# A one-sequence group at each end of a 32-sequence pipeline of scans

### Which function is being tuned?

```python
def _mamba(h, ...):                       # layers 0 and 1; DI = 512 channels, DS = 16 states
    xm, z = split(h @ W_in)
    xm = silu(causal_conv4(xm) + conv_b)
    dtr, Bm, Cm = split(xm @ W_xp, [64, 80])
    dt = softplus(dtr @ W_dt + b_dt)
    # for each position t: hst = hst * exp(dt * A) + (dt * x) * B;  y = sum over s of hst * C
    y = (scan(...) + xm * D_param) * silu(z)
    return y @ W_out

x = x + gate * mamba(layernorm(x) * (1 + scale) + shift)[perm, inv_perm]   # layer 0
x = x + out(silu(film(layernorm(softmax_attention(layernorm(x))))))        # attention
x = x + gate * mamba(layernorm(x) * (1 + scale) + shift)                   # layer 1
x = x + out(silu(film(layernorm(linear_attention(layernorm(x))))))         # linear attention
```

### What was edited?

The groups become 17: the first and the last hold one sequence, the 15 between them two. The tiles of a one-sequence group are half as wide (256 positions), with the same number of instructions. The plan of the segments at both ends is rewritten, and the places of their pieces with it; the segments `even` and `odd` of the middle stay in the plan. The order of the scans is now a list, from which the scan before, and the buffer slot of `dtx` and of the B and C rows in DRAM, are taken (the slot was the layer before). The linear attentions of the last groups can run in lane a too, with buffers of the attention, and the last group's residual stays in `x_b`, with no way through DRAM.

```diff
-NG = B // GB
+SIZES = [1] + [GB] * ((B - 2) // GB) + [1]
+NG = len(SIZES)
+SEQ = [sum(SIZES[:g]) for g in range(NG)]
...
-PLAN = [odd(-1),
-        step((0, 0), [("front0", 1)], [("rest0", 0)], "first"),
-        step((0, 1), [("back0", 0), ("attn_a", 0), ("attn_b", 0), ("front1", 0)],
-             [("mid0", 1), ("rest0", 1), ("mid1", 0)], "second"),
-        odd(1)]
-for _i in range(2, NG - 1):
+LAST = NG - 1
+PLAN = [step(None, [("front0", 0)], [("mid0", 0)], "before"),
+        step((0, 0), [("front0", 1)], [("rest0", 0), ("mid0", 1)], "first"),
+        step((0, 1), [("back0", 0), ("attn_a", 0), ("front1", 0)], [("rest0", 1), ("mid1", 0)], "second"),
+        step((1, 0), [("back0", 1), ("front0", 2)], [("rest1", 0), ("mid0", 2)], "third"),
+        step((0, 2), [("attn_a", 1), ("attn_b", 1), ("front1", 1)],
+             [("rest0", 2), ("back1", 0), ("lin_a", 0), ("mid1", 1)], "fourth"),
+        odd(2)]
+for _i in range(3, LAST):
     PLAN += [even(_i), odd(_i)]
-PLAN += [even(NG - 1),
-         step((1, NG - 2), [("back0", NG - 1), ("attn_a", NG - 1), ("attn_b", NG - 1), ("front1", NG - 1)],
-              [("rest1", NG - 2), ("lin_b", NG - 3)], "last_but_one"),
-         step((1, NG - 1), [], [("back1", NG - 2), ("mid1", NG - 1), ("rest1", NG - 1), ("lin_a", NG - 2),
-                                ("lin_b", NG - 2)], "last"),
-         step(None, [], [("back1", NG - 1), ("lin_a", NG - 1), ("lin_b", NG - 1)], "end")]
+PLAN += [step((0, LAST), [("attn_b", LAST - 1), ("front1", LAST - 1)],
+              [("rest0", LAST), ("back1", LAST - 2), ("mid1", LAST - 1)], "last_but_two"),
+         step((1, LAST - 1), [("back0", LAST), ("attn_a", LAST), ("front1", LAST)],
+              [("rest1", LAST - 1), ("lin_a", LAST - 2), ("lin_b", LAST - 2), ("mid1", LAST)], "last_but_one"),
+         step((1, LAST), [("back1", LAST - 1), ("lin2_a", LAST - 1)], [("rest1", LAST)], "last"),
+         step(None, [("back1", LAST), ("lin2_a", LAST)], [("lin_b", LAST - 1)], "end")]
+ORDER = [p[0] for p in PLAN if p[0]]
...
+def slot(l, g):
+    return ORDER.index((l, g)) % 2
...
                 nc.vector.tensor_tensor_scan(
-                    tile[:, :, :].rearrange("p n t -> p (n t)"),
-                    da[s % (AHEAD + 1)][:, :, :, :].rearrange("p n b s -> p (n b s)"),
-                    z.rearrange("p n t -> p (n t)"), 0.0, ALU.mult, ALU.add).then_inc(pc.next(f"scan{s}"), 1)
+                    line(hw[s % RING], g), line(da[s % (AHEAD + 1)], g), line(z, g), 0.0, ALU.mult, ALU.add).then_inc(pc.next(f"scan{s}"), 1)
...
-            follows = scan_now is not None and scan_then is not None and scan_now[0] != scan_then[0]
+            follows = scan_now is not None and scan_then is not None
```

More of the change, by code:

```diff
@@ L199 @@
 PLACES = {
+    "before": {
+        "front0": {
+            "pe": [-99.9375, -99.875, -99.8125, -99.75, -99.6875, -99.625, -99.5625, -99.5, -99.4375],
+            "act": [-99.9375, -99.875, -99.75, -99.6875, -99.625, -99.5625, -99.5, -99.4375, -99.375,
+                    -99.3125, -99.25],
+            "dve": [-99.91666, -99.83334, -99.75, -99.66666, -99.58334, -99.5, -99.41666, -99.33334, -99.25],
+            "pool": [-99.8, -99.6],
+            "sp": [-99.8, -99.6],
+        },
+        "mid0": {
+            "pe": [-99.375, -99.3125, -99.25, -99.1875, -99.125, -99.0625],
+            "act": [-99.8125, -99.1875, -99.125, -99.0625],
+            "dve": [-99.16666, -99.08334],
+            "pool": [-99.4, -99.2],
+            "sp": [-99.4, -99.2],
+        },
+    },
@@ new lines @@
+            "act": [-33.33333, 0.05, 2.43333, 5.6, 6.6, 9.6, 12.85, 13.43333, 13.76667],
+            "dve": [0.665, 12.732, 13.55333, 13.77667],
+            "pool": [1.3, 13.3, 14.21667, 14.38333],
+            "sp": [-1.96, -1.92],
+        },
+        "mid0": {
+            "pe": [27.63333, 27.96667, 29.63333, 29.96667, 30.63333, 30.96667],
+            "act": [14.6, 29.9475, 30.795, 31.6425],
+            "dve": [31.71667, 32.10333],
+            "pool": [31.86333, 32.17667],
+            "sp": [30.96333, 31.72667],
@@ new lines @@
+        "front1": {
+            "pe": [27.55, 27.8, 28.05, 28.63333, 28.96667, 29.63333, 29.96667, 30.5, 30.7],
+            "act": [26.43333, 26.76667, 27.43333, 27.76667, 28.6, 29.439, 29.778, 30.117, 30.456, 30.795,
+                    31.134],
+            "dve": [25.732, 25.866, 29.4975, 29.665, 29.8325, 30.066, 30.132, 30.198, 30.264],
+            "pool": [26.71667, 26.88333],
+            "sp": [-1.84444, -1.82222],
+        },
+        "rest0": {
+            "pe": [0.8, 1.6, 2.66, 3.8, 5.8, 7.55, 8.7, 8.9],
+            "act": [-33.33333, 0.05, 2.6, 4.6, 5.76667, 6.6, 7.3, 8.5, 8.7],
+            "dve": [0.665, 7.665, 9.11, 9.22],
+            "pool": [5.71667, 8.8, 10.71667, 10.88333],
+            "sp": [-1.88889, -1.86667],
+        },
@@ new lines @@
+        "mid1": {
+            "pe": [30.9, 31.1, 31.538, 31.776, 32.014, 32.252],
+            "act": [10.6, 31.473, 31.812, 32.151],
+            "dve": [31.71667, 32.10333],
+            "pool": [31.86333, 32.17667],
+            "sp": [30.96333, 31.72667],
+        },
+    },
+    "third": {
+        "back0": {
+            "pe": [4.8, 6.8, 9.9, 10.9, 11.1],
+            "act": [-50, 6.6, 8.43333, 8.76667],
+            "dve": [10.665, 11.165, 12.165, 12.55333, 12.77667],
+            "pool": [-66.66666, -33.33333],
+            "sp": [-1.97143, -1.94286],
+        },
+        "front0": {
+            "pe": [18.9, 19.8, 21.8, 22.8, 23.8, 24.8, 25.9, 26.76667, 27.03333],
+            "act": [13.6, 18.6, 20.6, 21.6, 22.6, 24.6, 25.6, 27.6, 28.6, 29.665, 30.23],
+            "dve": [16.165, 16.665, 24.665, 25.165, 25.665, 27.665, 28.165, 28.55333, 28.77667],
+            "pool": [16.71667, 16.88333],
+            "sp": [-1.85714, -1.82857],
+        },
+        "rest1": {
+            "pe": [0.8, 1.9, 3.8, 5.8, 8.8, 10.7, 12.63333, 12.96667],
+            "act": [0.05, 0.6, 2.6, 4.6, 7.3, 9.6, 11.6, 14.43333, 14.76667],
+            "dve": [1.165, 13.165, 15.11, 15.22],
+            "pool": [1.3, 12.8, 14.21667, 14.38333],
+            "sp": [-1.91429, -1.88571],
+        },
+        "mid0": {
+            "pe": [28.8, 29.8, 30.8, 31.5975, 31.895, 32.1925],
+            "act": [15.8, 30.795, 31.36, 31.925],
+            "dve": [31.71667, 32.10333],
+            "pool": [31.86333, 32.17667],
+            "sp": [30.96333, 31.72667],
+        },
+    },
@@ new lines @@
+            "dve": [32.14513, 32.17649, 32.20784, 32.23919, 32.27054, 32.30189, 32.33324, 32.36459,
+                    32.39595],
+            "pool": [32.07222, 32.17667],
+            "sp": [-1.83077, -1.81538],
+        },
+        "rest0": {
+            "pe": [0.8, 3.96667, 4.96667, 7.96667, 8.8, 9.7, 13.96667, 14.13333],
+            "act": [-33.33333, 0.05, 6.6, 7.3, 8.6, 9.43333, 9.76667, 14.43333, 14.6],
+            "dve": [1.665, 13.165, 15.11, 15.22],
+            "pool": [2.3, 13.3, 15.15, 15.25],
+            "sp": [-1.92308, -1.90769],
+        },
@@ new lines @@
+        "back1": {
+            "pe": [15.8, 17.54, 17.78],
+            "act": [15.7, 15.9],
+            "dve": [17.165, 17.665, 18.665, 19.11, 19.22],
+            "pool": [15.35, 15.45],
+            "sp": [-1.89231, -1.87692],
+        },
+        "lin_a": {
+            "pe": [23.8, 24.8, 25.7, 28.63333, 29.8, 31.3476, 31.3714, 31.419, 31.5142, 31.6332, 31.657],
+            "act": [19.43333, 23.3, 24.76667, 25.6, 27.5, 27.7, 29.24739, 29.32109, 29.39478, 29.46848,
+                    29.54217, 29.61587],
+            "dve": [19.665, 21.665, 25.165, 25.665, 26.165, 26.665, 27.165, 27.665, 28.165, 28.665,
+                    31.42405, 31.51811, 31.61216, 31.89433, 31.92568],
+            "pool": [22.3, 31.65444, 31.75889],
+            "sp": [-1.86154, -1.84615],
+        },
@@ new lines @@
+        "mid1": {
+            "pe": [32.3472, 32.371, 32.3948, 32.4186, 32.4424, 32.4662],
+            "act": [29.83696, 32.26891, 32.34261, 32.41631],
+            "dve": [32.4273, 32.45865],
+            "pool": [32.28111, 32.38556],
+            "sp": [30.96333, 31.72667],
+        },
+    },
+    "odd": {
+        "back0": {
+            "pe": [2.767, 3.033, 3.7, 3.9, 4.1],
+            "act": [0.433, 4.3, 4.5, 4.7],
+            "dve": [5.414, 5.498, 5.581, 5.665, 5.749],
+            "pool": [0.367, 5.3],
+            "sp": [-1.467, -1.356],
+        },
+        "attn_a": {
[3 rows of a table added]
+            "act": [6.35, 6.6, 6.85, 8.35, 8.6, 10.433, 10.767, 11.767, 12.656, 12.767, 12.878, 12.989,
+                    13.433, 13.767, 14.6, 15.575, 15.65, 15.8, 15.875, 15.95, 16.025, 16.35, 16.475, 16.6,
+                    16.725, 16.85, 16.975, 17.6, 19.3, 19.7, 19.9],
+            "dve": [5.832, 5.916, 11.414, 11.665, 11.749, 11.832, 11.916, 12.027, 12.055, 12.082, 12.11,
+                    12.137, 12.193, 12.248, 12.275, 12.303, 12.464, 12.598, 12.732, 12.866, 19.11, 19.165,
```

(167 more changed lines are left out.)

764 lines of the change are left out of this document (379 added, 385 removed), and 38 rows, old and new, of the table PLACES.

### What did one profiled run look like?

One profiled execution on the slowest core, in us unless ns is written; L12 is line 12 of the kernel. 1 busy time (PEld: TensorE's weight loads), 2 busy tenths in 40 slices (PEclk: granted clock), 3 DMA queues, 4 the chain that ended last, 5 costly groups with the idle time before them and its releaser, 6 DMA issues.

```text
span 5269.9 us, 54869 instructions
## 1 busy us (share of the span) xinstructions
PE 4424.5 (84%) x16792; PEld 2410.3 (46%) x16792; DVE 4659.3 (88%) x4552; ACT 3297.2 (63%) x5598; POOL 4054.6 (77%) x2840
## 2 busy tenths in 40 slices
PE   5688888888888888988888898888889888888765
PEld 2344445444444544444454454444444444444433
DVE  3885899989999998999999999999999999897573
ACT  3455576666766666676766666666667676665352
POOL 2864887878888787888878788887878788786472
PEclk8778899989999998998989999999999899898777
DMA  5753676667767676776767677676766667675361
GB/s 192 241 193 127 228 250 219 240 220 244 244 232 245 221 241 219 244 245 222 247 215 244 225 249 241 226 254 211 245 235 240 231 235 258 206 242 182 106 227 55
DMA packets 355050, 1164.53 MB, mean 221 GB/s; under 512 B 39347, under 2 KB 79330, under 8 KB 354758
## 3 DMA queue, kind: packets, MB, share of 16 engines
q1 hardware_dynamic: 309388, 1105.98, 61.4%
q10 hardware_dynamic: 45370, 55.04, 3.3%
HBM read 1140.78 MB, written 20.10 MB: 220 GB/s over the span
## 4 chain that ended last, share of the span: by engine, by line
DVE 44%; PE 28%; issue 14%; ACT 7%; DMA 3%; POOL 3%; ACTq 0%; DVEq 0%; POOLq 0%; SPq 0%
DVE hw L1241 23%; DVE ps L1227 11%; PE ps L1483 4%; PE ps L1128 4%; PE ps L900 4%; PE ps L1343 2%; ACT da L1177 2%; PE ps L909 2%; DMA bs<-bc_scratch 2%; PE ps L1510 2%; DVE mx L1603 2%; ACT L776 2%; POOL hw L1259 2%; DVE stats L826 1%; PE ps L1426 1%
## 5 line engine op out<-in xcount | busy, mean ns | idle before, releaser
L1259 POOL TENSOR_TENSOR hw<-hw,cs 128x1024 f32<-128x1024 f32 x1024 | 2414.2, 2358 | 519.4 <-DVE hw L1241 474.5
L1241 DVE TENSOR_TENSOR_SCAN hw<-da,ps 128x1024 f32<-128x1024 f32 x1024 | 2335.4, 2281 | 27.0 <-PE ps L1128 5.5
L1177 ACT ACTIVATE da<-dt,a_neg 128x510 f32<-128x510 f32 x2048 | 1331.0, 711 | 236.4 <-DVE hw L1241 233.9
L1266 POOL TENSOR_TENSOR hw<-hw 128x512 f32<-128x512 f32 x1024 | 1298.5, 1268 | 69.6
L1227 DVE TENSOR_TENSOR ps<-ps,bs 128x1024 f32<-128x1024 f32 x1024 | 1257.0, 1228 | 68.5 <-DMA bs<-bc_scratch 34.3
L1128 PE MATMUL ps<-hw,ident 128*128 128x512 f32 x2048 | 1150.8, 665 | 64.6 <-POOL hw L1266 64.2
L1128 PEld LDWEIGHTS ps<-hw,ident 128*128 128x128 f32 x2048 | 399.7, 211 | 477.3 <-issue 306.3
L900 PE MATMUL ps<-hT,w_in 128*128 128x512 f32 x1024 | 525.2, 644 | 92.0 <-DVE dt L1088 56.5
L1578 ACT ACTIVATE pts<-ps 128x512 f32<-128x512 f32 x512 | 278.6, 592 | 348.7 <-PE ps L1510 348.7
L776 ACT ACT_TABLE_LOAD x345 | 442.6, 1283 | 6.1
L1483 PE MATMUL ps<-k,q 32*128 32x256 f32 x2048 | 353.1, 470 | 93.9 <-DVE mx L1603 80.9
(11 more groups left out here) (180 smaller groups left out, 5283.1 us busy)
## 6 DMA issues: line engine op xcount, KB each, us to landing
bs<-bc_scratch SPq DMA_DIRECT2D x1024, 512.0 KB, 4.9
cs<-bc_scratch SPq DMA_DIRECT2D x1024, 512.0 KB, 3.7
taps<-taps_scratch SPq DMA_DIRECT2D x32, 512.0 KB, 7.0
xhat<-in_x ACTq DMA_DIRECT2D x16, 512.0 KB, 4.0
gate<-gates_scratch ACTq DMA_DIRECT2D x64, 128.0 KB, 5.8
x_b<-in_x ACTq DMA_DIRECT2D x16, 512.0 KB, 10.3
x_scratch<-x_b ACTq DMA_DIRECT2D x16, 512.0 KB, 3.4
x_c<-x_scratch ACTq DMA_DIRECT2D x16, 512.0 KB, 6.2
```

What stands on the lines that cost most here:

```text
L1177: ins = nc.scalar.activation(da[q % (AHEAD + 1)][:, k, :, 1:S], dt_[:, c, :].rearrange("p (b s) -> p b s", b=GB)[:, :, 1:S], ACT.Exp, scal ...
L1241: nc.vector.tensor_tensor_scan(tile[:, :, :].rearrange("p n t -> p (n t)"), da[s % (AHEAD + 1)][:, :, :, :].rearrange("p n b s -> p (n b s)"),
L1259: nc.gpsimd.tensor_tensor(tile[:, :, :], tile[:, :, :], cs[s % C_RING][:, :, :], ALU.mult)\
L1266: nc.gpsimd.tensor_tensor(tile[:, 0, :], tile[:, 0, :], tile[:, 1, :], ALU.add)\
```

### How long did it take before?

| | before |
|---|---|
| time, median of 3 runs (us) | 5254.92 (5250.87 to 5263.99) |
| the profiled execution's own time, and its span (us) | 5271.6, 5269.9 |
| VectorE busy (us) | 4659.3 (88%) |
| TensorE matmul busy (us) | 4424.5 (84%) |
| GpSimd busy (us) | 4054.6 (77%) |
| ScalarE busy (us) | 3297.2 (63%) |
| VectorE busy between 560 and 4700 us | 3917.0 of 4140.0 |
| VectorE busy from 0 to 260 us, from 4900 to 5270 us | 161.5 of 260, 200.8 of 370 |
| data moved | 1164.53 MB, mean 221 GB/s |

### Did it help?

Run time went down by 1.0%.

The changed kernel takes 5211.67 us (median of 5 runs, 5182.33 to 5214.62), the kernel before 5254.92 us (5 runs, 5250.81 to 5273.55). The ratio is 0.990 with a 95% interval of 0.9876 to 0.9925: 43 us less.

What follows compares the result with a forecast made beforehand. At head and tail the kernel was taken as not bound by VectorE's throughput. Head to 630 us, 27 usual scans to 4775 and the tail gave 5210 on the profile's scale, 5195 as timed; predicted 5200 us, range 5150 to 5255.

Steps and rivals of the forecast that it cites:

- Its sum on the profile's scale: Whole kernel: estimated starts, usual scans and tail give 5210 us, where the kernel before has 5270: 60 us less.
- Tail, forecast 435 us: After the usual scans: half scan under last attention and full front 140 us, full scan 155, half scan 80, end 60.
- The mechanism is the one that was named: Head and tail: not bound by VectorE's throughput; scans wait for fronts and attentions, and a chain follows the last scan.
- the old end as 106 us: Kernel before, behind its last scan: back and two linear attentions in a row, 106 us; the change was to make it 60.
- Head, forecast to be almost free: Estimated starts: first scan 90 us, half scan to 170, full to 320, half to 405, full with two attentions to 630.
- the half scans, taken at 80 and 85 us: Head: first half scan from 90 to 170 us, second from 320 to 405 us.
- the full scan with two attentions, taken at 225 us: Head, last scan before the usual ones: from 405 to 630 us, like the old second scan, which took 231 us.
- The half scan, taken as 60 us of work: Each half scan: half a step about 1.75 us on VectorE, so some 60 us, and 80 with its pieces.
- Usual scans, 27 at 153.5 us: Middle: 27 usual scans at 153.5 us each, from 630 to 4775 us.
- The strongest way to the other side: Half scans too short to cover lanes' chains: three take 125 us, ending near 5320 us; slower by over 0.3%: chance 0.10.
- 15 us off the span: Whole kernel: 5210 us on the profile's scale was taken as 5195 us as timed.

### Why the prediction came out as it did

The prediction said 5200 us (5150 to 5255) and faster; the kernel took 5211.67 us. Its sum on the profile's scale, 5210 us, met the span of 5210.1 by luck: the head took 22 us more than forecast, the usual scans 14 less and the tail 7 less. (The forecast counts a scan from its first `dtx`, and so do these three numbers and those of the forecast's terms below. The stretches of the traces start at the first scan instruction, 2 to 8 us later.)

**The main cause of the gain is the tail, 86 us by the stretches of the two traces (512.0 to 425.7 us from the start of the last segments to the end); the head gives 29 us of it back.** With the new tail alone, under the old head and with 31 of the 32 sequences, the kernel took 5021.23 us in one run, its head 475.1 us as in the kernel before and its tail 422.2 us as in the changed one.

**Tail, forecast 435 us: 140 for a half scan, 155 for a full one, 80 for a half one, 60 behind the last scan.** From its first `dtx` it took 427.7 (121.9 + 168.2 + 83.4 + 54.2). The mechanism is the one that was named: what cannot be hidden under a scan is the chain of one lane, and the new plan leaves no segment of the tail with two softmax attentions. With a last group of two sequences, only one scan lies between the two scans of that group, and both attentions had to run beside it; the half group is what lets them be spread. The stretch up to the start of the last scan was 270.9 us for one scan before, and is 290.2 for one and a half now; with 76.4 us taken off for the half scan that is 57 us less. Behind the last scan 100.1 us became 54.2, 46 less. The last scan gives back 17: 81.3 us where half of a usual one would be 76.4, and 141.0 us before where a usual one is 152.8. Of the end's 46 us, 34 come from running the two linear attentions there in two lanes, each with PSUM banks of its own: with both put back into one lane the end took 87.9 us and the kernel 5241.34 us. Of the other 12, some 10 are by the traces that the first linear attention there no longer waits for the last scan's back. (The forecast took the old end as 106 us, from a scan instruction at 5160.2 that it held for the last; the last one ended at 5169.7.) The share of 57 us for the softmax attentions is read from the two traces; it was not undone by itself in the tail, but the same move was tried at the head, below.

**Head, forecast to be almost free (usual scans from 630 us, where the old head and one usual scan make about 625).** This is the step that failed: the first usual scan began at 651.9 us. The mis-sized terms are the half scans, taken at 80 and 85 us and measured at 90.8 and 93.0, and the full scan with two attentions, taken at 225 us and measured at 232.6; the first scan began at 86.3 instead of 90, and the first full scan took 149.2 of the forecast 150. Against the kernel before, the head loses 29 us by the stretches: the two half scans cost 188.5 us where a usual scan costs 152.8, the segment with two attentions is still there and costs 4 us more (attention, attention, front and mid in a row, 237 us, over a scan that had ended after 142 us), and the first scan instruction comes 11.5 us earlier. The half scans had no attention to cover. Moving one of the two attentions over the half scan ahead of it brought the two segments from 330.4 to 287.8 us and the kernel to 5162.08 us, ratio 0.9826 (0.9795 to 0.9858) against 0.990 (0.9876 to 0.9925). So the change does at the tail what it leaves undone at the head.

**The half scan, taken as 60 us of work.** VectorE's half step was taken at 1.75 us, half of 3.51; it is 1.91 us, and GpSimd's is 2.00 us, so 64 us. In the second half scan of the head, 93.8 us by the trace, VectorE was busy for 72.5 us, some 62 of them in half steps and the rest in other pieces. Most of its 21 us of idle time are these two waits (who waited for what: us in total, times, longest):

```profile
DVE ps L1442 <- DMA bs<-bc_scratch: 12.4, 17, 2.5
DVE dt L1293 <- ACT dt L1228: 6.5, 2, 6.3
```

A half step is half as long, but its load of B rows is not: 4.0 us from issue to landing for 256 KB against 4.9 us for 512 KB. So the loads are less well hidden: VectorE waited 12.4 us for them here, and 27.3 us in all 27 usual scans together.

**Usual scans, 27 at 153.5 us.** They took 153.0 from `dtx` to `dtx`, 14 us less in all, which with the 7 us of the tail made good the 22 us of the head. The 153.5 was what a mean over 29 scans left when the one with two attentions was taken at 255 us; that one took 270.9.

**The strongest way to the other side**, half scans that are too short to cover the lanes' chains (three of them at 125 us), did not come true at that price: those three took 94.7, 93.8 and 81.3 us, as none of them had a softmax attention beside it. The half scan that had one took 123.8 us, and the forecast had that one at 140.

**From the profile to the clock on the wall.** The forecast took 15 us off the span, as the profiled execution of before was 17 us above its median. That of after was at its median, so the correction did not hold; this is the 12 us between 5200 and 5211.67.

### What carries over to other kernels?

In a software pipeline, cost the head and the tail segment by segment: a segment takes the longer of its main work and its longest lane of dependent pieces, and a single busy share hides that. Smaller first and last batches pay where they spread the long pieces over more segments; at the head, where they did not, they cost 29 us. There a half and a full scan cost 330 us together with both attentions over the full one, and 288 us with one attention over each. What runs behind the last main stage is a chain of dependent pieces; here two independent chains beside each other were worth 34 of the 46 us by which the end became shorter.

### What did the runs show of the hardware that was not expected?

Halving the width of an instruction did not halve its time: scan 2281 to 1217 ns, multiply on VectorE 1227 to 697, multiply on GpSimd 2360 to 1270, add on GpSimd 1269 to 726 ns. And with a second chain of short matmuls beside the first the matmuls ran faster: at the end of the kernel the matmuls' busy time fell from 50.5 to 37.0 us at nearly the same number of them (168 and 166), with the granted clock at 0.91 instead of 0.69. The chains gained less: of the two linear attentions side by side one took 33.7 us and the other 38.1, one after the other 36.7 and 39.6.
